# Attention heads packed in 51 rows, scores and maxima on opposite row halves of TensorE

**Profile.** How to read it: one execution, slowest core, us unless ns; L and a number is a source line. 1 busy time by engine, 2 the same in 40 slices (tenths; PEclk the granted TensorE clock), 3 DMA queues, 4 the chain that set the end, 5 groups by cost and what they waited for, 6 DMA issues and landing times.

```text
span 3348.3 us, 109004 instructions
## 1 busy us (share of the span) xinstructions
PE 3151.8 (94%) x42733; PEld 1251.1 (37%) x42733; DVE 2745.8 (82%) x2714; ACT 2247.9 (67%) x4321; POOL 761.3 (23%) x618
## 2 busy tenths in 40 slices
PE   4799999999999999999999999999999999999984
PEld 3133434334343333434333343434434333433321
DVE  7888878878888788888888888888888888888842
ACT  0067767766677676767777677777767777777674
POOL 1212212222022222112222221222222122222111
PEclk7699999999999999999999999999999999999997
DMA  8533344253443443445434344443433444444201
GB/s 191 126 75 71 84 93 107 61 115 83 89 104 91 100 92 82 101 87 109 104 94 84 93 86 93 103 108 90 105 81 90 96 87 109 100 98 79 56 30 34
DMA packets 172426, 308.08 MB, mean 92 GB/s; under 512 B 36762, under 2 KB 67118, under 8 KB 171694
## 3 DMA queue, kind: packets, MB, share of 16 engines
q1 hardware_dynamic: 171886, 300.59, 40.9%
HBM read 203.99 MB, written 96.49 MB: 90 GB/s over the span
## 4 chain that ended last, share of the span: by engine, by line
PE 85%; DVE 7%; issue 4%; ACT 2%; DMA 1%; SPq 0%; DVEq 0%; ACTq 0%
PE sc L745 25%; PE ring L756 25%; PE acc L769 24%; PE ring L690 6%; DVE mx L1144 5%; PE ring L708 2%; PE ring L724 2%; ACT probs L845 1%; DMA xt<-rest_t 1%; DVE xhat L1108 0%; PE ring L734 0%; DMA res_sb<-resid 0%; DVE stats L1089 0%; ACT L852 0%; ACT L845 0%
## 5 line engine op out<-in xcount | busy, mean ns | idle before, releaser
L845 ACT ACTIVATE probs<-sc 128x512 f32<-128x512 f32 x4096 | 2154.1, 602 | 873.1 <-PE sc L745 864.5
L1144 DVE TENSOR_REDUCE mx<-ring 128x1 f32<-128x1024 f32 x2048 | 2426.1, 1219 | 357.6 <-PE ring L756 357.1
L745 PE MATMUL sc<-q_aug,k_aug 99*32 99x512 bf16 x16384 | 1277.5, 384 | 61.3 <-issue 38.5
L756 PE MATMUL ring<-k_aug,q_aug 96*32 96x512 bf16 x16384 | 1277.6, 388 | 47.9 <-DVE mx L1144 38.7
L769 PE MATMUL acc<-probs,v_sb 128*32 128x512 f32 x8192 | 1067.4, 596 | 0.7 <-ACT ctx_t L864 0.7
L745 PEld LDWEIGHTS sc<-q_aug,k_aug 99*32 99x32 bf16 x16384 | 416.6, 95 | 1155.1 <-ACT probs L845 888.6
L756 PEld LDWEIGHTS ring<-k_aug,q_aug 96*32 96x32 bf16 x16384 | 424.8, 97 | 451.5 <-DVE mx L1144 117.5
L363 POOL CAST msp<-mx 128x32 bf16<-128x32 f32 x64 | 13.3, 209 | 1398.2 <-DVE mx L1144 1398.2
L769 PEld LDWEIGHTS acc<-probs,v_sb 128*32 128x32 f32 x8192 | 248.4, 110 | 213.5 <-ACT ctx_t L864 9.7
L905 POOL TENSOR_TENSOR ctx_t<-ctx_t,rden_b 128x2048 f32<-128x2048 f32 x32 | 146.4, 4574 | 729.6 <-DMA rden_b<-rdens 729.6
L984 DVE TENSOR_SCALAR q<-ring,w_a 128x1024 f32<-128x1024 f32 x62 | 79.6, 1284 | 45.7 <-PE ring L690 45.7
(11 more groups left out here) (118 smaller groups left out, 951.9 us busy)
## 6 DMA issues: line engine op xcount, KB each, us to landing
k_aug<-parts_k SPq DMA_DIRECT2D x384, 128.0 KB, 6.2
q_aug<-parts_q SPq DMA_DIRECT2D x384, 128.0 KB, 6.7
parts_k<-ksp SPq DMA_DIRECT2D x32, 768.0 KB, 4.2
parts_q<-qsp SPq DMA_DIRECT2D x32, 768.0 KB, 3.6
resid<-q SPq DMA_DIRECT2D x32, 512.0 KB, 2.8
xv<-xt SPq DMA_DIRECT2D x32, 512.0 KB, 4.9
res_sb<-resid SPq DMA_DIRECT2D x32, 512.0 KB, 5.9
rden_b<-rdens SPq DMA_DIRECT2D x256, 64.0 KB, 2.3
```

The lines of the kernel that those rows point to most:

```text
L745: last = pe.matmul(sc[32 * c:32 * c + 32, i % 3, :], k_aug[0:KM, g % 2, h, 128 * kc + 32 * c:128 * kc + 32 * c + 32], q_aug[0:KM, g % 2, h ...
L756: last = pe.matmul(region[32 * c:32 * c + 32, half, :], q_aug[0:KR, par, h, 128 * qb + 32 * c:128 * qb + 32 * c + 32], k_aug[0:KR, par, h, ...
L845: act.activation(probs[:, n % PRING, j, :], sc[:, i % 3, :], ACT.Exp).then_inc(s["exp_done"], 1)
L1144: dve.tensor_reduce(mx[:, u // 32, u % 32 // 4, u % 4:u % 4 + 1], region, AX.XY, ALU.max).then_inc(free, 1)
```

**Timings so far.**

- time, median of 3: 3351.62 us (3350.63 to 3353.87)
- profiled execution: 3350.09 us, span 3348.3 us
- granted TensorE clock, mean: 0.968
- PE / DVE / ACT / POOL busy: 94% / 82% / 67% / 23%
- chain that ended last: PE 85%, DVE 7%, issue 4%
- exponentials (ACT): x4096, 602 ns each
- maxima (DVE): x2048, 1219 ns each
- score / maximum / context matmuls: x16384 / x16384 / x8192

**Reference program.**

```python
x = x + attn(layernorm(x))            # 16 heads, d = 8
#   w = softmax(q k^T / sqrt(8)); out = (w v) Wo^T + bo
y = layernorm(x)
nodes = {-1: y}
for c in range(6):
    nsrc = min(c + 1, 5); s = c - nsrc
    q = ew[c,0] * (nodes[c-1] @ We[eq] + be[eq])
    k = ew[c,1] * (nodes[s] @ We[ek] + be[ek])
    v = ew[c,2] * (nodes[s + nsrc//2] @ We[ev] + be[ev])
    nodes[c] = act_w[c] * mha(q, k, v) + q      # 8 heads, d = 16
x = x + layernorm(nodes[5])
```

**Patch.** For steps 0 to 6 the padding is dropped: a head takes 6 x 8 = 48 rows plus 3, and two heads share a slot of the operand tiles, one at partition 0, one at 64. Every matmul of these steps is a tile of 64 rows by 32 columns, four per score as before. In steps 0 to 5, where both the scores and the next step's maxima are of this kind, score and half a maximum tile are issued in turn, on opposite row halves, and the heads are ordered for that. Loads of the operands become twice as many, each of half the rows and half the heads. The -1 rows come by transfers. The loop over steps 1 to 8 is unrolled on every engine.

```diff
-LOOPS = [(1, 4), (9, 10)]
+LOOPS = [(9, 10)]
+DKA = 8
+KRA = TERMS * DKA
+KMA = KRA + 3
+PAIRED = 2 * B - 1
+def paired(step):
+    return 0 <= step < PAIRED
+def rows_and_slot(step, hg, j, high):
+    if paired(step):
+        base = 64 * (j % 2)
+        return slice(base, base + (KMA if high else KRA)), GROUP * hg + j // 2
+    return slice(0, KM if high else KR), GROUP * hg + j
+def score_head(step, at):
+    return (0, 2, 1, 3)[at] if paired(step) and paired(step + 1) else at
+def max_head(step, u):
+    return (1, 0, 3, 2)[u % 4] if paired(step) else u % 4
...
+            def attention_loads(par, hg):
+                for e in range(2):
+                    heads = slice(GROUP * hg, GROUP * hg + 2)
...
+                    for t, (pk, pq) in enumerate([(0, 0), (0, 1), (0, 2), (1, 0), (1, 1), (2, 0)]):
+                        at = slice(64 * e + DKA * t, 64 * e + DKA * t + DKA)
+                        sp.dma_start(k_aug[at, par, heads, :], src_k[pk]).then_inc(aug_loaded[hg], 16)
+                        sp.dma_start(q_aug[at, par, heads, :], src_q[pq]).then_inc(aug_loaded[hg], 16)
...
             def score(g, pair, n, j):
...
-                for c in range(4):
-                    last = pe.matmul(sc[32 * c:32 * c + 32, i % 3, :], k_aug[0:KM, g % 2, h, 128 * kc + 32 * c:128 * kc + 32 * c + 32],
-                                     q_aug[0:KM, g % 2, h, 512 * qh:512 * qh + 512], start=True, stop=True)
+                rows, h = rows_and_slot(g, hg, score_head(g, j), True)
+                for m in column_tiles(g):
+                    last = pe.matmul(sc[m, i % 3, :], k_aug[rows, g % 2, h, 128 * kc + m.start:128 * kc + m.stop],
+                                     q_aug[rows, g % 2, h, 512 * qh:512 * qh + 512], start=True, stop=True)
...
+            def max_scores(g, pair, u, half):
+                hg, qb = u // 32, u % 32 // 4
+                rows, h = rows_and_slot(g + 1, hg, max_head(g + 1, u), False)
+                region = claim(pe, g, pair, ("max", u)) if half == 0 else ring[:, ring_use(g, ("max", u))[1]]
...
+                if half:
+                    last.then_inc(s["ring_full"], 1)
...
+                        if paired(g) and paired(g + 1):
+                            for k in range(2):
+                                score(g, pair, n, 2 * half + k)
+                                max_scores(g, pair, 2 * n + half, k)
+                            continue
```

More of the change, by code:

```diff
@@ L219, in preln_attention_cell @@
     mrows = dram("mrows", [2, 3, GROUP, S], BF16)
+    negs = dram("negs", [3, 2, S], BF16)
     with ExitStack() as ctx:
@@ L310, in preln_attention_cell @@
             k_split q_split m_split k_step q_step m_step pool_tick dve_tick sp_tick
-            mrow_dram mrow_loaded0 mrow_loaded1 parts_stored aug_loaded0 aug_loaded1
+            negs_stored negs_loaded mrow_dram mrow_loaded0 mrow_loaded1 parts_stored aug_loaded0 aug_loaded1
             den_stored den_loaded rden_done rden_stored rden_loaded ctx_done ctx_step q1_stored node_stored loaded x1_loaded
@@ L333, in claim, with mrow_total @@
             return ring[:, r]
+        def mrow_total(step, pair):
+            v = 16 * (step + min(step, PAIRED))
+            if pair is None:
+                return v
+            return v + (64 if paired(step) else 32) * pair
         def filled(eng, g, pair, use):
@@ L509, in aug_loads @@
                 heads = slice(GROUP * hg, GROUP * hg + GROUP)
+                if paired(g + 2):
+                    attention_loads(par, hg)
+                    return
+                if g + 2 < PAIRED + 2:
+                    for e in range(2):
+                        sp.dma_start(k_aug[KR:KM, par, GROUP * hg + 2 * e:GROUP * hg + 2 * e + 2, :], negs).then_inc(aug_loaded[hg], 16)
                 src_k = parts_k[par].rearrange("a (j g) d t -> g a d j t", g=2)[hg]
@@ L515, in aug_loads, with negs_loads @@
                     sp.dma_start(q_aug[DH * t:DH * t + DH, par, heads, :], src_q[pq]).then_inc(aug_loaded[hg], 16)
+            def attention_loads(par, hg):
+                for e in range(2):
+                    heads = slice(GROUP * hg, GROUP * hg + 2)
+                    src_k = parts_k[par].rearrange("a (j e g) d t -> g e a d j t", g=2, e=2)[hg, e, :, 0:DKA]
+                    src_q = parts_q[par].rearrange("a (j e g) d t -> g e a d j t", g=2, e=2)[hg, e, :, 0:DKA]
+                    for t, (pk, pq) in enumerate([(0, 0), (0, 1), (0, 2), (1, 0), (1, 1), (2, 0)]):
+                        at = slice(64 * e + DKA * t, 64 * e + DKA * t + DKA)
+                        sp.dma_start(k_aug[at, par, heads, :], src_k[pk]).then_inc(aug_loaded[hg], 16)
+                        sp.dma_start(q_aug[at, par, heads, :], src_q[pq]).then_inc(aug_loaded[hg], 16)
+            def negs_loads(par):
+                for e in range(2):
+                    for hg in range(2):
+                        sp.dma_start(k_aug[64 * e + KRA:64 * e + KMA, par, GROUP * hg:GROUP * hg + 2, :], negs).then_inc(s["negs_loaded"], 16)
             def mrow_move(g, pair, hg, par, done, before):
@@ L525, in mrow_move @@
                 hold(sp, s["mrow_dram"], done * 64)
-                sp.dma_start(q_aug[KR:KM, par, GROUP * hg:GROUP * hg + GROUP, :], mrows[hg]).then_inc(mrow_loaded[hg], 16)
+                if paired(g if hg else g + 1):
+                    for e in range(2):
+                        sp.dma_start(q_aug[64 * e + KRA:64 * e + KMA, par, GROUP * hg:GROUP * hg + 2, :],
+                                     mrows[hg].rearrange("a (j e) t -> e a j t", e=2)[e]).then_inc(mrow_loaded[hg], 16)
+                else:
+                    sp.dma_start(q_aug[KR:KM, par, GROUP * hg:GROUP * hg + GROUP, :], mrows[hg]).then_inc(mrow_loaded[hg], 16)
             def mrow_loads(g, pair, hg):
-                v = 16 * (g if hg else g + 1)
-                return v if pair is None else pair * 32 + v
+                return mrow_total(g if hg else g + 1, pair)
             def body(g, pair):
@@ L551, in body @@
                     if g == 1:
-                        sp.wait_ge(s["consts"], 3)
+                        sp.wait_ge(s["consts"], 2)
                     for h in range(HEADS):
@@ L591, in body @@
                     aug_loads(g, 1)
+                    sp.wait_ge(s["consts"], 1)
+                    sp.dma_start(negs, k_aug[KR:KM, 0, 2:4, :]).then_inc(s["negs_stored"], 16)
+                    sp.wait_ge(s["negs_stored"], 16)
+                    negs_loads(0)
                 if g < STEPS:
@@ L608, in body @@
                         second_part()
+                        negs_loads(1)
                 if has_proj(g) and g > G0:
@@ L635, in _ @@
                 load(raw[:, at:at + NODES, :], w.rearrange("c p d -> p c d"), 2)
-            for g in range(G0, LOOPS[1][0]):
+            for g in range(G0, LOOPS[0][0]):
                 body(g, None)
-            iterations(sp, body, LOOPS[1][0])
+            iterations(sp, body, LOOPS[0][0])
             hold(sp, s["final_stored"], 16 * B)
@@ L742, in score, with column_tiles @@
                 hg, qh, kc = n // 16, n // 8 % 2, n % 8
-                h = GROUP * hg + j
-                for c in range(4):
-                    last = pe.matmul(sc[32 * c:32 * c + 32, i % 3, :], k_aug[0:KM, g % 2, h, 128 * kc + 32 * c:128 * kc + 32 * c + 32],
-                                     q_aug[0:KM, g % 2, h, 512 * qh:512 * qh + 512], start=True, stop=True)
+                rows, h = rows_and_slot(g, hg, score_head(g, j), True)
+                for m in column_tiles(g):
+                    last = pe.matmul(sc[m, i % 3, :], k_aug[rows, g % 2, h, 128 * kc + m.start:128 * kc + m.stop],
+                                     q_aug[rows, g % 2, h, 512 * qh:512 * qh + 512], start=True, stop=True)
                 last.then_inc(s["scores_ready"], 1)
-            def max_scores(g, pair, u):
-                hg, qb, h = u // 32, u % 32 // 4, u // 32 * GROUP + u % 4
-                region = claim(pe, g, pair, ("max", u))
+            def max_scores(g, pair, u, half):
+                hg, qb = u // 32, u % 32 // 4
+                rows, h = rows_and_slot(g + 1, hg, max_head(g + 1, u), False)
+                region = claim(pe, g, pair, ("max", u)) if half == 0 else ring[:, ring_use(g, ("max", u))[1]]
                 par = (g + 1) % 2
[L754 to L758, removed]
+                for m in column_tiles(g + 1):
+                    last = pe.matmul(region[m, half, :], q_aug[rows, par, h, 128 * qb + m.start:128 * qb + m.stop],
+                                     k_aug[rows, par, h, 512 * half:512 * half + 512], start=True, stop=True)
+                if half:
+                    last.then_inc(s["ring_full"], 1)
+            def column_tiles(step):
+                return [slice(32 * c, 32 * c + 32) for c in range(4)]
             def pv(g, pair, t):
@@ L785, in body @@
                         if has_max(g):
-                            max_scores(g, pair, 2 * n + half)
```

(21 more changed lines are left out.)

**After the run.** Slower: a run takes 2.1% more time than it did.

The changed kernel takes 3422.18 us (3419.05 to 3424.74, 4 runs) against 3352.74 us, a ratio of 1.0207, 95% interval 1.0192 to 1.0222. The profiled execution took 3421.7 us (span 3419.8), with a mean granted clock of 0.955 against 0.968.

What follows compares the result with a forecast made beforehand. Where the change acts, TensorE was taken to bound the kernel, with VectorE setting the pace afterwards. Six steps gaining 9 us each (54 us) and perhaps 2 us from unrolling gave 3297 us, range 3265 to 3350.

Steps and rivals of the forecast that it cites:

- unrolling removes perhaps 2 more at the loop's branches: At the branches of the loop over steps 1 to 8: unrolling it saves perhaps 2 us.
- opposite halves stream together: Steps 0 to 5: each pair of score and half maximum costs 0.215 us, not 0.43, on opposite row halves.
- The rival named for the slower side: No overlap, and tile height changes twice a slot cost 0.1 us each: 45 us, giving 3395 us; slower has chance 0.15.
- 1.75: TensorE's work in one slot, in us, after falling by 0.86; some 27 us a step.
- VectorE then sets the pace: Even steps: TensorE has spare time; VectorE's 82.23 us plus a few for jitter give about 87.
- a gain of 9 us in each of six steps: Steps 0 to 5, even and odd alike, each get 9 us shorter, 54 us together.
- The odd steps had been put at 103 falling to 94: Odd attention steps, with layer norm: VectorE work some 5 us more, stalls stay; 103 us becomes about 94.
- the clock holds in the paired steps: Steps 0 to 5: the granted clock should hold, as it was 1.00 with scores and context product alone.

**Why the prediction was wrong.**

**The main cause, outside the prediction.** The change unrolls a loop ahead of the loop over the node steps, and so moves this node loop, whose code is the same, from place 35 to place 193 in TensorE's compiled program (counted from the last multiple of 256 instructions, the size in which instructions are loaded). The edge between two loaded blocks then falls right behind the loop's first matmul. The branch back stops TensorE for 3.0 us, lets one matmul run, and stops it for 4.6 us more while the next block is loaded. In the windows of 10 us with the stops and behind them the granted clock is 0.60 and 0.88, with eight matmuls taking 1.38 us and not 0.6; before the change it was 0.97 and 0.86 there. In most iterations TensorE also stops for 1 to 3 us at a block edge near the end of the body, and in several for 0.7 to 1.5 us at one some 75 us behind the branch. An iteration takes 203.0 us instead of 193.2, and 18 of the loop's steps took 88 us more. The stops add about 7 of the 9.8 us; that the rest is the lower clock is likely, but no run takes the two apart. With 98 idle instructions ahead of the loop, which put it back to place 35, the changed kernel took 3342.13 us instead of 3422.18, 14 us of them for these instructions. With the loop of the kernel before moved to place 193 and nothing else changed, that kernel took 3468.71 us instead of 3358.25, 23 us of them for the instructions that move it. With only the unrolling added, which moves the loop to place 193 too, the kernel before took 3455.87 us. The Trainium skill, "Runtime: NRT & Kernel Launch", section "Instruction fetch mechanics", has that a taken branch out of the blocks held costs a load of instructions; the stop of 2.7 us at each branch before the change agrees with it.

**The step that failed** is "unrolling removes perhaps 2 more at the loop's branches". The unrolling was priced at the loop that it takes away and not at the loop that it moves. Its sign was wrong, and its size: about 90 us were lost in the node loop, and nothing was gained at the branches removed. With the unrolling alone, and the node loop put back to place 35 by 98 idle instructions, the kernel took 3373.3 us, some 3359 without the 14 us of these instructions, against 3358.25. At the three branches removed TensorE had stood still for 9.9 us; without them it waits 11.3 us, in the same three steps, for the load of a projection's input, which the stops had hidden. The loss in the node loop also explains why the range, 3265 to 3350, missed: the changed kernel at place 35 took 3342.13 us, inside it. It was still some 30 us above the 3297 forecast even when the idle instructions are taken off, because the gain of the pairs had been put too high.

**Right: opposite halves stream together.** The forecast was that a score and half a maximum on opposite row halves cost one time and not two. In the trace they start 0.02 us apart, and pairs follow each other every 0.23 us where 0.215 had been forecast. With both on the same half they start 0.23 us apart, the kernel took 3429.39 us instead of 3367.73 (both with the node loop at place 201), and a slot 2.70 us instead of 2.49. The rival named for the slower side was that there is no overlap and that the two changes between tile heights in a slot cost 0.1 us each. The first half is false. The second is true in size: in the changed kernel the next score starts 1.00 us after the context product and not 0.86, and the context product 0.34 us after the last pair and not 0.23. But with the overlap a slot's TensorE work is about 2.0 us (1.00 + 3 x 0.23 + 0.34, where 1.75 had been forecast) and stays below VectorE's 2.44 us for two maxima, so these changes are not what made the kernel slower.

**Right: VectorE then sets the pace; wrong: by how much.** The forecast was a gain of 9 us in each of six steps, 54 in all. Measured in the even steps was 96.3 to 90.2, about 6 (in the last of the three only 1, as the step behind it is the one at the border, below): VectorE was busy for 81.45 of 90.20 us and idle for 8.8, where 5 had been allowed. In an even step of the changed kernel with its loop put back, 4.6 us of idle time stood before the maxima and 4.2 before the six larger copies that follow a projection, value or output product, for which VectorE waits while TensorE works on the product:

```profile
L1224 DVE TENSOR_REDUCE mx<-ring 128x1 f32<-128x1024 f32 x65 | 76.3, 1217 | 4.6 <-PE ring L826 2.6
L1063 DVE TENSOR_SCALAR q<-ring,w_a 128x1024 f32<-128x1024 f32 x2 | 2.6, 1285 | 1.7 <-PE ring L760 1.7
L1057 DVE COPY v_sb<-ring 128x512 f32<-128x512 f32 x2 | 1.3, 686 | 0.7 <-PE ring L778 0.7
L1063 DVE TENSOR_SCALAR k<-ring,w_a 128x1024 f32<-128x1024 f32 x1 | 1.3, 1286 | 1.0 <-PE ring L760 1.0
L1210 DVE SCALAR_TENSOR_TENSOR node_t<-ring,w_o,res_sb 128x1024 f32<-128x1024 f32 x1 | 1.3, 1284 | 0.8 <-PE ring L794 0.8
```

The odd steps had been put at 103 falling to 94; they were 107 to 110 and fell to 102 to 105. The 103 came from a mean that took in the first distance between value copies, 89.4 us from 127.2 to 216.6, which is shorter than the later ones. And with the branch gone, TensorE waits 2.8 to 5.0 us in each odd step from step 3 to step 7 for the load ahead of the projection, a wait that the forecast did not have. Up to step 6 the gain was 28 us, half of the 54.

**Missed: the step at the border.** In step 6 the scores are 64 rows high, and the maxima of step 7 are 128 high. That step's timeline in the changed kernel:

```profile
839.93 1.03 PE L841 MATMUL acc<-probs,v_sb 128*32 128x512 f32 x8
840.89 0.41 PE L812 MATMUL sc<-q_aug,k_aug 51*32 51x512 bf16 x8
841.23 0.61 PE L823 MATMUL ring<-k_aug,q_aug 96*32 96x512 bf16 x8
...
842.82 1.03 PE L841 MATMUL acc<-probs,v_sb 128*32 128x512 f32 x8
```

A slot takes 2.89 us instead of 2.61, and the distance from step 6 to 7 grew from 106.7 to 112.9 us. The Trainium skill, "TensorEngine Tiling (Array Packing)", section "Key Properties", says that changing the tiling mode drains TensorE; the 0.28 us a slot are in line with it. Steps 6 to 9 gave back 9 of the 28 us, 6 of them in this step; the rest shows in the kernel with the unrolling alone too. All in all the pairs are worth 31 us: with 98 idle instructions in both, the unrolled kernel took 3373.3 us without the pairs and 3342.1 with them.

**Right: the clock holds in the paired steps.** It was granted at 1.00 in the even step from 508.80 to 599.00 us, with TensorE no longer the limit, and at 0.97 and 0.94 in the odd steps that end at 508.8 and 704.2 us, where the kernel before had 0.95 and 0.97. Where it fell much further than before was at the branches of the node loop.

**What to carry to other kernels.**

When a change alters how many instructions stand ahead of a loop, look at the loop: compare its length per iteration in both traces before explaining the code that was changed, and look for stops marked "issue" within a few instructions of its start. The edges of the loaded blocks are 256 instructions apart, but not at the multiples of 256 of the compiled program; the trace shows where they are (here seven instructions behind the loop's start). Here the place was worth 90 us, three times the 31 us of the idea itself, and could be had back by filler ahead of the loop (98 instructions for 14 us; 8 for part of it). A score and half a maximum overlapped only when neighbours in the program used opposite row halves: on the same half the kernel took 62 us more. And in the step where neighbours differ in height a slot grew from 2.61 to 2.89 us.

**What the runs showed that had not been expected.**

- 98 semaphore increments in a row held TensorE's queue for 14.04 us and 158 for 23.28 us, about 0.145 us each.
- Two of the 22 block edges inside the body of the loop stopped TensorE for up to 3.7 us with the loop at places 193 and 201, and none at place 35. In the changed kernel the load of one such block started at 1440.79 us and took 1.6, and TensorE resumed at 1443.82. Why these two blocks come late isn't settled by these runs.
- Removing three branches of the first loop gave nothing, though each had a piece of 3.2 to 3.4 us in the chain before the change. The stops had hidden a load: without them TensorE waited 2.3 to 4.6 us in the same steps for the transfer that brings a projection's input.
